# Strassen matmul chain: the operand sums put on VectorE alone, the seven products reordered, three and four operand slots, W transposed by the host

## The edit

- The products come in the order P2, P1, P6, P7, P4, P5, P3 in place of P1, P6, P7, P4, P5, P3, P2, with their loads, evictions and Gelu waits reordered to suit.
- GpSimd forms no sums in the loop. VectorE forms S1 to S4 (8 instructions in a unit). S4 is written over A11 and not into the extra tile.
- The B sums are all VectorE's. In the 18 units that are not F1 or UK there are 8 instructions, some of them written over B11 and B21; in the 10 F1 and UK units there are 14, which leave B untouched. Before VectorE had 6 in each unit.
- High and low parts of A have three slots and those of B four; parts of A are made two steps ahead and not one.
- The host hands over W^T of the four attention weights and one table of the parameter columns, so that the transposes and small loads fall away.
- The decay of batch 1 is spread with 2 matmuls and not 4; the gain of its scan and the softmax's last scaling go from VectorE to ScalarE; the softmax tiles are spread over the V unit. The scan starts 6 steps later.

```diff
-P1, P6, P7, P4, P5, P3, P2 = range(7)
+
+
+P2, P1, P6, P7, P4, P5, P3 = range(7)
...
-LAST_P = {Q0: P4, Q1: P5, Q3: P3, Q2: P2}
+B_AT = {P2: B21, P1: B11, P4: B21, P5: B11, P3: B22}
+
+LAST_P = {Q0: P4, Q1: P5, Q3: P3, Q2: P1}
+FIRST = (P2, P6, P7, P4)
...
-WT_STEPS = (1, 4, 8, 11)
+SCAN_AT, SCAN_STEP = 10, 7
+NORM_AT = 67
+TOK_AT, TOK_STEP = 71, 3
+
+SOFT_AT = (12, 13, 18, 19, 20, 20, 21, 22)
+A_SLOTS, B_SLOTS = 3, 4
...
+def in_place(n):
+
+    return KINDS[n] not in (F1, UK)
+
+
+def differences(n):
+
+    return (P6, P7) if in_place(n) else (P6, P7, P4, P5)
...
-    wt_d = [a[f"L1_conv_W{n}"].rearrange("(i p) c -> i p c", p=P) for n in "kqvd"]
+    wt_d = {n: a[f"L1_conv_W{n}_T"].rearrange("(t p) c -> p t c", p=P) for n in "kqvd"}
...
-                eng.wait_ge(gelu_done, 8 * (n // 2) + {Q0: 2, Q1: 4, Q3: 6, Q2: 8}[q])
+                eng.wait_ge(gelu_done, 8 * (n // 2) + {Q2: 2, Q0: 4, Q1: 6, Q3: 8}[q])
...
-            def transposed_weights(gs):
...
-            def first_u(n, kh):
...
-            def second_u(n, kh):
...
-            def s1(n, h):
...
-            def s4(n, h):
...
-                        spread(tp[0], bcur[:], 1).then_inc(dec1_bc, 1)
+                        pe.wait_ge(dec1_st, 16 * 4)
+                        for h in range(2):
+                            rows = slice(2 * h * R, 2 * (h + 1) * R)
+                            last = nc.tensor.matmul(tp[0][:, h * HALF:(h + 1) * HALF], bcur[rows], dec1_q[rows],
+                                                    start=True, stop=True)
+                        last.then_inc(dec1_bc, 1)
...
-            def weight_hooks(gs):
...
-                if gs >= 2:
-                    act.wait_ge(mm_done, gs - 1)
+                if gs >= A_SLOTS:
+                    act.wait_ge(mm_done, gs - A_SLOTS + 1)
...
+            def s1(n, h):
+                ready_a(dve, n, A21)
+                ready_a(dve, n, A22)
+                x = a_half(n, A21, h)
+                nc.vector.tensor_tensor(x, x, a_half(n, A22, h), ALU.add).then_inc(a_sum, 1)
+            def s2(n, h):
+                dve.wait_ge(a_sum, sum_count(n, f"S1_{h}"))
+                dve.wait_ge(a_lo, step(n, 2 * P1 + h) + 1)
+                x = a_half(n, A11, h)
+                nc.vector.tensor_tensor(x, a_half(n, A21, h), x, ALU.subtract).then_inc(a_sum, 1)
+            def s3(n, h):
+                dve.wait_ge(a_sum, sum_count(n, f"S2_{h}"))
+                if h:
+                    dve.wait_ge(a_lo, step(n, 2 * P7) + 1)
+                elif n:
+                    dve.wait_ge(a_lo, step(n - 1, 2 * P7 + 1) + 1)
+                nc.vector.tensor_tensor(vs[:], a_half(n, A22, h), a_half(n, A11, h), ALU.subtract).then_inc(a_sum, 1)
+            def s4(n, h):
+                dve.wait_ge(a_sum, sum_count(n, f"S3_{h}"))
+                dve.wait_ge(a_lo, step(n, 2 * P6 + h) + 1)
+                ready_a(dve, n, A12)
+                x = a_half(n, A11, h)
+                nc.vector.tensor_tensor(x, a_half(n, A12, h), x, ALU.subtract).then_inc(a_sum, 1)
+            def sums(gs):
+                n, s = divmod(gs, STEPS)
+                if s == 0:
+                    s1(n, 0)
+                    t1(n, 0)
+                if s == 1:
+                    s1(n, 1)
+                    s2(n, 0)
+                    t1(n, 1)
+                if s == 2:
+                    s2(n, 1)
+                if s == 3:
+                    s3(n, 0)
+                if s == 4:
+                    s3(n, 1)
+                if s == 6:
+                    s4(n, 0)
+                if s == 7:
+                    s4(n, 1)
+            def t1(n, kh):
+                if not in_place(n):
+                    return
+                ready_b(dve, n, B12, kh)
+                dve.wait_ge(b_lo, piece(n, P1, kh) + 1)
+                x = b_half(n, B11, kh)
+                nc.vector.tensor_tensor(x, b_half(n, B12, kh), x, ALU.subtract).then_inc(t_sum, 1)
+            parts = [0]
+            def part(ins):
+                parts[0] += 1
+                ins.then_inc(b_part, 1)
+                dve.wait_ge(b_part, parts[0])
 
             def b_add(n, p, kh):
 
                 r = piece(n, p, kh)
+                x = pb_raw[:, r % B_SLOTS]
+                b11, b12, b21, b22 = (b_half(n, q, kh) for q in (B11, B12, B21, B22))
+                tt = nc.vector.tensor_tensor
                 slot_free(dve, r)
                 if p == P7:
+                    tt(x, b22, b12, ALU.subtract).then_inc(b_sum, 1)
+                elif p == P6 and in_place(n):
                     ready_b(dve, n, B22, kh)
-                    x, y = b_half(n, B22, kh), b_half(n, B12, kh)
-                elif p == P4:
-                    ready_b(dve, n, B21, kh)
-                    x, y = b_half(n, B21, kh), us[:, 2 * kh:2 * kh + 2, :]
+                    dve.wait_ge(t_sum, t_count(n, f"T1_{kh}"))
+                    tt(x, b22, b11, ALU.subtract).then_inc(b_sum, 1)
+                elif p == P6:
+                    for q in (B11, B12, B22):
+                        ready_b(dve, n, q, kh)
+                    part(tt(x, b22, b12, ALU.subtract))
+                    tt(x, x, b11, ALU.add).then_inc(b_sum, 1)
+                elif p == P5:
+                    tt(x, b12, b11, ALU.subtract).then_inc(b_sum, 1)
                 else:
-                    x, y = b_half(n, B12, kh), b_half(n, B11, kh)
-                nc.vector.tensor_tensor(pb_raw[:, r % 3], x, y, ALU.subtract).then_inc(b_sum, 1)
+                    part(tt(x, b21, b22, ALU.subtract))
+                    part(tt(x, x, b12, ALU.add))
+                    tt(x, x, b11, ALU.subtract).then_inc(b_sum, 1)
+            def t4(n, kh):
+                dve.wait_ge(b_sum, b_count(n, P6, kh))
+                dve.wait_ge(b_lo, piece(n, P2, kh) + 1)
+                x = b_half(n, B21, kh)
+                nc.vector.tensor_tensor(x, x, pb_raw[:, piece(n, P6, kh) % B_SLOTS], ALU.subtract).then_inc(t_sum, 1)
 
...
-                        if gs == step(un, at + 1):
+                        if gs == step(un, at + 2):
...
-                            dve.wait_ge(rec_seq, T * b + i + 1)
-                            nc.vector.tensor_scalar(x, x, smx[:, 3, t:t + 1], None, ALU.mult).then_inc(att_rdy, 1)
...
+                        if gs == step(B * UNITS_F + UNITS_A * b + 2, at + 3):
+                            act.wait_ge(rec_seq, T * b + i + 1)
+                            nc.scalar.activation(x, x, ACT.Copy, scale=smx[:, 3, t:t + 1]).then_inc(att_rdy, 1)
...
             a_low(0)
-            b_low(0, P1, 0)
-            b_low(0, P1, 1)
+            b_low(0, P2, 0)
+            b_low(0, P2, 1)
+            a_low(1)
             for gs in range(STEPS * NU):
                 q, h = divmod(gs, 2)
-                nxt = divmod(q + 1, PRODUCTS)
+                n, p = divmod(q + 1, PRODUCTS)
                 more = q + 1 < PRODUCTS * NU
-                if gs + 1 < STEPS * NU:
-                    a_low(gs + 1)
-                if h and gs:
+                if gs:
                     evict(gs - 1)
-                if more and nxt[1] in (P7, P4, P5):
-                    b_add(*nxt, h)
-                if not h and gs:
-                    evict(gs - 1)
+                if more and p in differences(n):
+                    b_add(n, p, h)
+                if gs + 2 < STEPS * NU:
+                    a_low(gs + 2)
                 if more:
-                    b_low(*nxt, h)
+                    if p == P6 and in_place(n):
+                        t4(n, h)
+                    b_low(n, p, h)
+                sums(gs)
                 beside(gs)
```

More of the change, by code:

```diff
@@ L92, in step, with b_count, t_count @@
     return STEPS * n + s
[L96 to L101, removed]
+SUMS = [("S1_0", 0), ("S1_1", 1), ("S2_0", 1), ("S2_1", 2), ("S3_0", 3), ("S3_1", 4), ("S4_0", 6), ("S4_1", 7)]
 def sum_count(n, name):
-    return 12 * n + sums(n).index(name) + 1
+    return len(SUMS) * n + [s[0] for s in SUMS].index(name) + 1
+def in_place(n):
+    return KINDS[n] not in (F1, UK)
+def differences(n):
+    return (P6, P7) if in_place(n) else (P6, P7, P4, P5)
+def b_count(n, p, kh):
+    return sum(2 * len(differences(m)) for m in range(n)) + 2 * differences(n).index(p) + kh + 1
+def t_count(n, name):
+    return 4 * sum(in_place(m) for m in range(n)) + ["T1_0", "T1_1", "T4_0", "T4_1"].index(name) + 1
 def x_use(n):
@@ L148, in build @@
         cols = sb("cols", [P, NCOL])
-        bcur = sb("bcur", [R, P], F32R)
-        wcol = sb("wcol", [P, 1])
+        bcur = sb("bcur", [P, P], F32R)
+        sel = sb("sel", [P, R])
         acol = sb("acol", [R, 5])
-        bst = sb("bst", [P, T, 4, 3])
-        dev = sb("dev", [P, T, 4])
+        with ExitStack() as g:
+            bst = sb("bst", [P, T, 4, 3], on=g)
+            dev = sb("dev", [P, T, 4], on=g)
         bst1 = sb("bst1", [P, T, 2 * T, 3])
-        dev1 = sb("dev1", [P, T, 2 * T])
-        st = sb("st", [P, 3 * B, 8, T])
+        with ExitStack() as g:
```

(78 more changed lines are left out.)

300 lines of the change are left out of this document (105 added, 195 removed).

## What the kernel has to compute

```python
# layer 0
xn = _ln(x, g_ssm, b_ssm)
dt = softplus(einsum('bsrc,c->bsr', xn, w_dt) + b_dt)
M  = where(tmask, exp(cs[:, :, None, :] - cs[:, None, :, :]), 0)   # cs = cumsum(dt * -exp(log_A))
ssm_out = einsum('btjr,bjrc->btrc', M, xn) + x                     # the kernel computes it as a scan
fn = _ln(ssm_out, g_ffn, b_ffn).reshape(b, s, 1024)
x  = ssm_out + gelu(fn @ W1 + bb1) @ W2 + bb2                      # W1 1024 x 4096
# layer 1, channels 1024, 32*32 positions
std = group_norm(x, gamma, beta)
v, k, q = conv1x1(std, Wv, bv), conv1x1(std, Wk, bk), conv1x1(std, Wq, bq)
attention = softmax(q @ k * 1024 ** -0.5).T
out = x + conv1x1(attention @ v, Wd, bd)
```

## The kernel as it stood

| what | value |
|---|---|
| time, median of 3 runs | 2565.09 us (2564.9 to 2568.96) |
| profiled execution, its own time | 2567.48 us |
| its span in the profile | 2565.4 us |
| TensorE busy, granted clock | 2354.7 us (92%), mean 0.97 |
| VectorE busy | 2095.7 us (82%), 1633 instructions |
| ScalarE busy | 1184.6 us (46%) |
| GpSimd busy | 1012.0 us (39%), 351 instructions |
| first matmul of the loop | at 144.98 us |
| chain that ended last, by engine | PE 53%, DVE 30%, issue 8%, ACT 6%, POOL 2% |

### One profiled run, no edit

The page is one execution under the profiler, slowest core; times in us unless marked ns, Lnnn a source line. Parts: engine busy times, 40 slices in busy tenths (PEclk is TensorE's granted clock), DMA queues, the critical chain, the costliest instruction groups (busy, mean ns, idle before and its releaser), DMA issues.

```text
span 2565.4 us, 26543 instructions
## 1 busy us (share of the span) xinstructions
PE 2354.7 (92%) x10393; PEld 1900.8 (74%) x10393; DVE 2095.7 (82%) x1633; ACT 1184.6 (46%) x1258; POOL 1012.0 (39%) x351
## 2 busy tenths in 40 slices
PE   4968999999999989999999998998799999988999
PEld 3756777777787768887878876777677777776777
DVE  6578988988878988788788888887788879876886
ACT  3544344355455454554545554345444453455432
POOL 0053344425433543354344543253154344531541
PEclk8789999999999999999999999999999999998999
DMA  3302222213322443323423541012013220110111
GB/s 141 131 17 91 67 75 97 93 52 108 118 69 104 166 154 99 99 82 115 125 92 89 173 161 69 1 66 66 0 66 131 99 99 1 66 66 1 66 66 66
DMA packets 134618, 220.92 MB, mean 86 GB/s; under 512 B 5608, under 2 KB 63072, under 8 KB 134496
## 3 DMA queue, kind: packets, MB, share of 16 engines
q1 hardware_dynamic: 133984, 219.17, 25.3%
q10 hardware_dynamic: 512, 0.06, 0.0%
HBM read 173.08 MB, written 46.14 MB: 85 GB/s over the span
## 4 chain that ended last, share of the span: by engine, by line
PE 53%; DVE 30%; issue 8%; ACT 6%; POOL 2%; DMA 1%; SPq 0%; ACTq 0%; POOLq 0%; DVEq 0%
PE ps L769 48%; DVE ring_lo L1209 9%; DVE pb_lo L1209 6%; DVE pb_raw L1233 5%; DVE reg_c L1271 3%; ACT ring_hi L897 3%; PE tp L637 2%; ACT pb_hi L914 2%; PE ps L655 1%; DVE reg_h L1271 1%; DVE smx L1348 1%; POOL reg_h L583 1%; DVE reg_c L1310 1%; PE ps L664 1%; POOL reg_h L589 1%
## 5 line engine op out<-in xcount | busy, mean ns | idle before, releaser
L769 PE MATMUL ps<-pb_hi,ring_hi 128*128 128x512 f32 x3136 | 997.9, 400 | 160.6 <-DVE reg_h L1271 36.1
L769 PE MATMUL ps<-pb_lo,ring_hi 128*128 128x512 f32 x3136 | 981.7, 395 | 0.0
L769 PE MATMUL ps<-pb_hi,ring_lo 128*128 128x512 f32 x3136 | 979.0, 394 | 0.0
L769 PEld LDWEIGHTS ps<-pb_hi,ring_hi 128*128 128x128 f32 x3136 | 580.9, 191 | 330.2 <-issue 197.4
L769 PEld LDWEIGHTS ps<-pb_hi,ring_lo 128*128 128x128 f32 x3136 | 597.8, 191 | 128.6
L769 PEld LDWEIGHTS ps<-pb_lo,ring_hi 128*128 128x128 f32 x3136 | 597.0, 190 | 128.4
L914 ACT ACTIVATE pb_hi<-pb_raw 128x1024 fp32r<-128x1024 f32 x168 | 178.2, 1061 | 466.8 <-DVE pb_raw L1233 466.8
L1209 DVE TENSOR_TENSOR pb_lo<-pb_raw,pb_hi 128x1024 fp32r<-128x1024 f32 x168 | 240.2, 1430 | 148.7 <-ACT pb_hi L914 148.7
L1209 DVE TENSOR_TENSOR ring_lo<-reg_w,ring_hi 128x1024 fp32r<-128x1024 f32 x160 | 280.4, 1753 | 89.1 <-ACT ring_hi L897 89.0
L607 POOL TENSOR_TENSOR vs<-reg_w 128x1024 f32<-128x1024 f32 x32 | 90.6, 2830 | 476.8 <-DVE ring_lo L1209 476.8
L897 ACT ACTIVATE ring_hi<-reg_w 128x1024 fp32r<-128x1024 f32 x160 | 168.8, 1055 | 225.4 <-PE ps L769 219.3
(11 more groups left out here) (181 smaller groups left out, 2508.0 us busy)
## 6 DMA issues: line engine op xcount, KB each, us to landing
reg_w<-in_L_conv_W SPq DMA_DIRECT2D x64, 1024.0 KB, 5.7
reg_w<-wt_scratch SPq DMA_DIRECT2D x24, 1024.0 KB, 5.2
wt_scratch<-wnat SPq DMA_DIRECT2D x32, 512.0 KB, 6.6
reg_f<-x_scratch SPq DMA_DIRECT2D x24, 512.0 KB, 6.8
x_scratch<-reg_c SPq DMA_DIRECT2D x16, 512.0 KB, 5.8
reg_c<-x_scratch SPq DMA_DIRECT2D x16, 512.0 KB, 8.3
reg_c<-in_x SPq DMA_DIRECT2D x8, 512.0 KB, 7.2
reg_w<-in_x SPq DMA_DIRECT2D x8, 512.0 KB, 8.4
```

The lines of the kernel that those rows point to most:

```text
L769: last = nc.tensor.matmul(ps[h][:, e * HALF:(e + 1) * HALF], w[:, e * P:(e + 1) * P], m, start=p in (P1, P5, P2) and k == 0 and i == 0, st ...
```

## Forecast, written ahead of the run

TensorE was taken to pace the loop, with VectorE making most of its gaps. From 2565 us, less 30 transposes, 55 gaps and 25 clock, plus 10 for overfull steps, came 2,465, taken as 2,470 us, range 2,400 to 2,550.

## On the chip

Faster: a run takes 4.7% less time than it did.

The changed kernel takes 2445.02 us (median of 4 runs, 2444.27 to 2446.72) against 2565.93 us before: a ratio of 0.9528, 95% interval 0.9511 to 0.9544, or 121 us less.

A forecast was written before the change was run, and what follows sets the result against it.

The forecast's parts named there:

- TensorE sets the pace, the gaps are VectorE's.: Loop: TensorE sets the pace; VectorE, feeding it and freeing its PSUM, makes most of its gaps, about 135 us.
- The matmul price of 0.227 us: Between 1000 and 1420 us 1,728 matmuls took 0.227 us each, so the loop's 9,408 need about 2,140 of 2,420 us.
- The surplus of a low part is the price of GpSimd, and goes.: VectorE's low parts: 1.753 us on average against 1.215 for a sum that met no GpSimd work; the surplus goes.
- VectorE's total stays near 2,060 us.: VectorE pays 413 us for 340 more sums, wins about 390 on the 784 low parts and 50 elsewhere.
- Gaps 55 us less, 10 more for overfull steps, the clock 25, transposes 30.: Whole kernel: 2565 less 30 transposes, 55 gaps and 25 clock, plus 10 for overfull steps, gives 2,465 us.
- The attention's waits halve, because latency falls and slots let parts be made ahead.: Attention: waits on evictions and low parts about halve, as sums skip GpSimd's 3 us and slots let parts come earlier.
- The calm FFN stretch wins little besides its transposes, since S1 waits for Gelu and the early steps are overfull.: FFN: little besides transposes; S1 waits for Gelu; steps 1-7 hold 6 instructions of 1.2 us against 5.5 us of matmuls.
- The other side, 5 us lost in each unit for 2,610 us,: VectorE's queue falls behind early in each unit; TensorE loses 5 us in each of 28, 140 in all; slower 0.10.

## Looking back

### Why the prediction was right, and where steps of it missed

The forecast was 2,470 us, within 2,400 to 2,550; measured were 2445.0 against 2565.9 before, 121 us less. Units of 336 matmuls are counted from 0 below: 0 to 15 the FFN (F1 even, F2 odd), 16 to 27 the attention, of which 18 and 24 are the score products (US) and 19 and 25 the V products (UV); the softmax runs beside the end of US and the start of UV. A low part is the difference that VectorE forms between an operand and its high part, both in SBUF.

**The main cause.** GpSimd's Strassen sums were what held the kernel up, and taking them off GpSimd is the largest single part of the gain. With the 224 A sums alone put back on GpSimd the changed kernel took 2548.1 us and not 2445.0, so 103 of the 121 us were lost again. With nearly all of GpSimd's arithmetic left out of the kernel before, it took 2405.9 us, 160 less, with no sums given to VectorE in their place. The second cause is the softmax: spread over three more steps on the kernel before it gave 46 us by itself (2519.7 us), and packed again on the changed kernel it cost 41 (2486.5 us). The weights transposed by the host gave 18 us (2547.9 us). Two and three slots in place of three and four cost 65 us (2510.5 us). These do not add up to 121: a part taken back on the changed kernel meets the others in their new place, and it takes more away than its share. Of the 121, then, 46 and 18 stand alone, and the other 57 came from the sums' move together with the slots, the new order and what else changed beside them. By place, the attention gave 84 us, unit 0 19, units 1 to 15 only 16, and the time ahead of the loop 3.

**TensorE sets the pace, the gaps are VectorE's.** Right. The matmul price of 0.227 us held. Of the 280 us of the loop beyond that price, put down as 135 of gaps, 50 of other instructions and near 90 of lower clock, 152 were gaps, 48 other instructions and 59 slower pairs. The time came from gaps (152 to 101 us), TensorE's other instructions (48 to 17) and slower pairs of matmuls (59 to 29), with 3 us ahead of the loop and some 7 in the draining at gaps.

**The surplus of a low part is the price of GpSimd, and goes.** Right. The low parts of A went from 1,753 ns to 1,218 after the change, and to 1,224 in the kernel before once GpSimd's arithmetic was left out (those of the operand tile that holds the weights; over all 784 the mean went from 1.71 us to 1.22, and to 1.48 with the A sums back on GpSimd). Additions with one input in PSUM took 1,214 ns before and 1,219 with the A sums back on GpSimd, while a B sum with two inputs in SBUF took 2,124 there and 1,215 in the changed kernel. The Trainium skill, page "SBUF — State Buffer", section "Who interferes with whom", has the rule: "A DVE instruction with two SBUF inputs contends with a GpSimd instruction that reads SBUF", and one with at most one SBUF input outside the two-port modes does not. This trace agrees in both halves, with the numbers just given.

**VectorE's total stays near 2,060 us.** It fell to 2,011: 340 more sums at 1.22 us were 414 us more, the 784 low parts 384 less (390 forecast). What was put at 50 us less elsewhere was 115.

**Gaps 55 us less, 10 more for overfull steps, the clock 25, transposes 30.** The terms came out near: gaps fell by 51 net, slower pairs by 29, other instructions by 31. The removed transposes were worth less by themselves than the 30 that were put down for them: 26 us of instructions went and 5 of new gaps came, for 18 us of time.

**The attention's waits halve, because latency falls and slots let parts be made ahead.** This step missed in its cause. The attention's gaps fell from 78 to 24 us, more than by half, while those of units 1 to 15 rose from 58 to 72. But the step put that down to GpSimd's latency and the slots, and did not name the softmax. The four units that the softmax runs beside held 61 of the 121 us, and 45 of it came with the softmax's steps alone, with GpSimd's sums and the two slots left as they were; the attention's gaps fell to 49 us by that. With GpSimd's arithmetic left out US and UV together still took 172 us, against 156 in the changed kernel and 187 before. What bound them was a round trip inside a step: ScalarE waited for VectorE's maximum (8.57 us in one step), VectorE then 2.25 us for ScalarE's high part, and a step lasted 8.75 us and more where its matmuls need 5.46. That is the kernel before; the changed kernel, from its timeline:

```profile
1727.22 1.21 DVE L1347 TENSOR_REDUCE smx<-reg_c 128x1 f32<-128x1024 f32 x1
...
1729.25 1.22 DVE L1270 TENSOR_TENSOR reg_c<-ps,reg_c 128x1024 f32<-128x1024 f32 x1 [0.63 <-PE ps L696]
...
1732.67 1.21 DVE L1347 TENSOR_REDUCE smx<-reg_c 128x1 f32<-128x1024 f32 x1
```

and ScalarE's:

```profile
1729.25 1.06 ACT L814 ACTIVATE ring_hi<-reg_w 128x1024 fp32r<-128x1024 f32 x1 [3.42 <-PE ps L696]
...
1732.59 1.15 ACT L924 ACTIVATE reg_c<-reg_c,smx 128x1024 f32<-128x1024 f32 x1
```

Exp comes a step after its maximum, the high part goes first, both engines wait for TensorE, and these two maxima are 5.45 us apart. That the gap term came out near is luck: a cause that it did not name made up for what it gave to the others.

**The calm FFN stretch wins little besides its transposes, since S1 waits for Gelu and the early steps are overfull.** The reason was right, the size was not: the stretch did not win its transposes either. Units 10 to 15 took 492.6 us before and 491.4 after. Their transposes, 19 us, went, and their gaps rose from 8.5 to 23.2 us: in F2 units 11 and 13 from 2.4 and 2.5 to 5.1, in the F1 units from none to 2.6, so these took 81.2 us where they had taken 79.9. S1 at the start of unit 11, from VectorE's timeline:

```profile
1089.13 1.22 DVE L1140 TENSOR_TENSOR reg_h<-reg_h 128x1024 f32<-128x1024 f32 x1 [3.33 <-ACT reg_h L873]
```

**The other side, 5 us lost in each unit for 2,610 us,** did not come. Units of the attention lost 1.1 to 2.1 us to gaps, apart from unit 16. It was near, though: units 2, 4 and 6 (F1) took 1 to 4 us longer than before, and with two and three slots 5 us more still, so 6 to 8 us longer than before.

**What stays open.** How much of GpSimd's price is the stretching of VectorE's instructions and how much its own latency of some 3 us a sum was not told apart; every run changed both. The later start of the scan, the new order of the products and the two matmuls for the decay were not tried alone, nor the softmax's delays without the scaling's move to ScalarE, nor more slots on the kernel before, nor was unit 0 taken apart: it fell by 19 us, and by 22 with GpSimd's arithmetic left out alone.

### What to carry to other kernels

Before work is given to GpSimd, price what it does to VectorE: look in the groups by shape for instructions of one size whose mean differs by operand, and compare those that read PSUM. The Trainium skill, page "Perfetto Trace Analysis", section "Optimizing Scalar/DVE Operations", warns that offloading between GpSimd and VectorE might not help; here taking 336 sums of GpSimd's off it made VectorE less busy, 2,011 us and not 2,096, though it issued 340 more. Where two engines hand a value back and forth beside a pipelined loop, put each stage in a later step, and list the units of a loop by length first: four of 28 held half of the gain. Where one engine's queue takes on more work, try more slots ahead of the engine it feeds: two and three in place of three and four cost 65 us here.

### What the runs showed of the hardware

An instruction of 8 elements can take as long as GpSimd's. VectorE's timeline in unit 16 of the kernel before, beside GpSimd's sums:

```profile
1591.71 0.15 DVE L1290 TENSOR_SCALAR st<-tp 128x8 f32<-128x8 f32 x1
...
1594.11 2.31 DVE L1063 TENSOR_TENSOR st<-st 128x8 f32<-128x8 f32 x1
1596.46 2.28 DVE L1064 TENSOR_SCALAR st<-st 128x8 f32<-128x8 f32 x1
1598.77 2.26 DVE L1065 TENSOR_TENSOR st<-st 128x8 f32<-128x8 f32 x1
```

GpSimd's own, two instructions in one line, and the changed kernel's:

```profile
1596.35 4.65 POOL L577 TENSOR_TENSOR us<-reg_c,us 128x1024 f32<-128x1024 f32 x2
```

```profile
1552.44 0.17 DVE L983 TENSOR_TENSOR st<-st 128x8 f32<-128x8 f32 x1
```

Six in a row took 1.7 to 2.3 us each where they take 0.17, as long as a GpSimd sum beside them (4.65 us for two), and TensorE's longest wait in that unit was 11.5 us; the one that reads PSUM (tp) kept its 0.15. So a VectorE instruction can pay for a whole GpSimd instruction however short it is: a chain of tiny ones is a bad place for it. The Trainium skill, page "SBUF — State Buffer", section "Who interferes with whom", calls the contention for the shared port pair "an exclusive lock"; these rows agree with that.

The granted clock followed the gaps: over the US and UV units it was 0.95 with a packed softmax and 1.00 with a spread one, and the first pair of matmuls after a gap of 5.97 us took 1.19 us and not 0.70, in the kernel before:

```profile
1774.88 0.70 PE L769 MATMUL ps<-pb_hi,ring_hi 128*128 128x512 f32 x2 [0.82 <-issue]
...
1786.58 1.19 PE L769 MATMUL ps<-pb_hi,ring_hi 128*128 128x512 f32 x2 [5.97 <-DVE reg_c L1271]
```

Over the loop the slower pairs cost 59 us before and 29 after, while the gaps fell by 51. With the softmax spread on the kernel before, gaps fell by 32 us and slower pairs by 18; packed again on the changed kernel, they rose by 29 and 12.
